# Fixed-point attention: where the value products stand in TensorE's order of work

**Profile.** How to read it: one execution, slowest core, us unless ns; L and a number is a source line. 1 busy time by engine, 2 the same in 40 slices (tenths; PEclk the granted TensorE clock), 3 DMA queues, 4 the chain that set the end, 5 groups by cost and what they waited for, 6 DMA issues and landing times. The chain is left out here.

```text
span 2072.2 us, 46774 instructions
## 1 busy us (share of the span) xinstructions
PE 1797.3 (87%) x16918; PEld 1371.9 (66%) x16918; DVE 1117.7 (54%) x3110; ACT 1075.3 (52%) x2831; POOL 646.0 (31%) x789
## 2 busy tenths in 40 slices
PE   5999999999389988999999996799994699998177
PEld 3677777776277775777777774578772476776177
DVE  4788888877467652222222223466554567665134
ACT  4999999999155553333333332355541344443022
POOL 2666666666422200000000002323313323211545
PEclk9999999999689999999999998799996799997589
DMA  6000000000355520000000002444321443423131
GB/s 205 2 2 2 0 0 0 0 1 1 80 141 132 135 58 1 1 1 1 0 0 0 0 1 93 119 116 101 93 55 45 110 116 88 121 65 113 70 104 54
DMA packets 50197, 115.31 MB, mean 56 GB/s; under 512 B 8232, under 2 KB 41042, under 8 KB 45918
## 3 DMA queue, kind: packets, MB, share of 16 engines
q1 hardware_dynamic: 47210, 106.65, 19.4%
q0 software_dynamic: 2816, 6.37, 0.9%
HBM read 82.38 MB, written 31.13 MB: 55 GB/s over the span
## 5 line engine op out<-in xcount | busy, mean ns | idle before, releaser
L1217 ACT ACTIVATE top_hT<-top_h_ps,L_ffn_b_sb 128x512 f32<-128x512 f32 x256 | 173.6, 687 | 223.6 <-PE top_h_ps L1155 223.1
L1164 PEld LDWEIGHTS top_y_ps<-down_sb,top_hT 128*128 128x128 f32 x2048 | 238.6, 192 | 30.1 <-issue 29.9
L847 ACT ACTIVATE cross_eT<-cross_st_ps 128x512 f32<-128x512 f32 x256 | 153.8, 602 | 192.8 <-PE cross_st_ps L759 191.3
L936 DVE TENSOR_REDUCE cross_nm<-cross_sn_ps 128x4 f32<-128x512 f32 x256 | 171.3, 685 | 131.4 <-PE cross_sn_ps L738 131.0
L1164 PE MATMUL top_y_ps<-down_sb,top_hT 128*128 128x128 f32 x2048 | 238.8, 275 | 0.0
L1155 PE MATMUL top_h_ps<-top_xT,up_sb 128*128 128x512 f32 x512 | 232.4, 597 | 0.0
L1326 DVE SCALAR_TENSOR_TENSOR top_acc<-top_y_ps,top_wt,top_acc 128x128 f32<-128x128 f32 x224 | 63.0, 344 | 310.5 <-PE top_y_ps L1164 310.5
L511 POOL TENSOR_TENSOR a_tw<-a_ex,a_rec 128x512 f32<-128x512 f32 x128 | 142.5, 1134 | 128.6 <-DVE a_rec L458 128.6
L422 DVE SCALAR_TENSOR_TENSOR a_qkv_i<-a_sg,a_qkv_ps 128x512 int32<-128x512 bf16 x192 | 125.0, 678 | 82.7 <-ACT a_sg L352 82.7
L1155 PEld LDWEIGHTS top_h_ps<-top_xT,up_sb 128*128 128x128 f32 x512 | 93.1, 192 | 93.5 <-issue 93.2
L376 ACT ACTIVATE a_ex<-a_dc 128x128 f32<-128x128 f32 x512 | 150.0, 297 | 1.3 <-DVE a_dc L446 1.1
(11 more groups left out here) (293 smaller groups left out, 4115.2 us busy)
## 6 DMA issues: line engine op xcount, KB each, us to landing
cross_qT<-scr_q SPq DMA_DIRECT2D x48, 384.0 KB
local_qT<-scr_q SPq DMA_DIRECT2D x24, 384.0 KB
cross_kT<-scr_k SPq DMA_DIRECT2D x32, 256.0 KB
scr_q<-cross_parts_q SPq DMA_DIRECT2D x16, 384.0 KB, 3.6
scr_k<-cross_parts_k SPq DMA_DIRECT2D x16, 384.0 KB, 7.5
cross_kT<-scr_k SPq DMA_DIRECT2D x16, 384.0 KB
scr_x<-top_blank SPq DMA_DIRECT2D x10, 520.0 KB, 7.4
top_xs<-scr_x SPq DMA_DIRECT2D x10, 520.0 KB, 3.7
```

The source lines that it names most:

```text
L847: nc.scalar.activation(eT[t % 2][:, 4 * c:4 * c + 4, :], st_ps[c % 2][:], ACT.Exp, scale=scale)\
L936: nc.vector.tensor_reduce(nm[:, 4 * c:4 * c + 4], sn_ps[c % 2][:], AX.X, ALU.max, negate=True)\
L1164: m = nc.tensor.matmul(y_ps[e % 2][:, b, :], hT[e % 2][:, c, b * S:(b + 1) * S], w["down"][:, e, c, :], start=(c == 0), stop=(c == FC - 1))
L1217: h = nc.scalar.activation(hT[e % 2][:, c, :], h_ps[c][:], ACT.Relu, bias=w["up_bias"][:, e, c:c + 1])
```

**Timings so far.**

| | us |
|---|---|
| median of 3 runs (2076.28 to 2078.82) | 2078.75 |
| the profiled execution's own time | 2074.02 |
| its span | 2072.2 |
| TensorE products busy, whole span | 1797.3 (87%) |
| VectorE busy | 1117.7 (54%) |
| ScalarE busy | 1075.3 (52%) |
| GpSimd busy | 646.0 (31%) |
| of the 60 us from 300 to 360 us: TensorE, VectorE, ScalarE, GpSimd busy | 57.87, 50.23, 56.59, 38.64 |

**Reference program.**

```python
def make_fxp(x):
    c = CLIP_VAL - EPS
    x = jnp.clip(x, -c, c)
    return jnp.trunc(x * SCALE) / SCALE
...
qkv = jnp.einsum('bnd,ed->bne', x, w_qkv)
q, k, v = (make_fxp(tohd(q)), make_fxp(tohd(k)), make_fxp(tohd(v)))
dots = make_fxp(jnp.einsum('bhnd,bhmd->bhnm', q, k) * scale)
attn = make_fxp(jax.nn.softmax(dots, axis=-1))
out = make_fxp(jnp.einsum('bhnm,bhmd->bhnd', attn, v))
out = make_fxp(jnp.einsum('bne,de->bnd', out, w_proj) + b_proj)
```

**Patch.** In TensorE's list, `av` (lag 12) moves from behind the projection of the values to ahead of the scores. Lags, waits, buffers and the lists of the other engines stay.

```diff
-                pipeline(pe, HP, [(QK, lambda g, hp: qkv(g, hp, 0)), (QK, lambda g, hp: qkv(g, hp, 1)), (TU, turn), (SC, scores),
-                                  (QK, lambda g, hp: qkv(g, hp, 2)), (AV, av), (PR, proj), (QK - 1, ln_turn)])
+                pipeline(pe, HP, [(QK, lambda g, hp: qkv(g, hp, 0)), (QK, lambda g, hp: qkv(g, hp, 1)), (TU, turn), (AV, av), (SC, scores),
+                                  (QK, lambda g, hp: qkv(g, hp, 2)), (PR, proj), (QK - 1, ln_turn)])
```

**Estimate beforehand.** The prediction took a loop through TensorE, ScalarE and VectorE to bound the attention steps: 40 steps at 0.75 us, 30 us, and little more for the others, about 32 us, giving 2111 us, range 2088 to 2130.

**After the run.** New time over old: 1.0221, so slower.

With the change the kernel takes 2123.94 us (median of 4 runs, 2119.8 to 2125.13) against 2077.52 us before (4 runs beside them): ratio 1.0221, 95% interval 1.0203 to 1.0240. It is slower by 46 us. The profiled execution's span grew from 2072.2 to 2123.3 us.

What follows compares the result with a forecast made beforehand.

Steps and rivals of the forecast that it cites:

- this ring: Attention stage: K, transposes, scores on TensorE; signs on ScalarE; score operations and V integer on VectorE; K again; value products join it.
- the wait of the keys' projection: Attention stage, K's load waiting for the V integer: 0.68 and 0.73 us, nearly all hidden, should become open TensorE idleness.
- the growth of a plain step: Attention stage, step without bias product or normalization: should grow by about 0.75 us, from 7.05 to 7.80 us.
- one step of 7.05 us: Attention stage before the change: the step read from 307.46 to 314.51 us, against which the new ring was set.
- the ring, put at 7.80 us: Attention stage after the change: 1.93 to scores, value products 1.02, scores 1.16, signs 0.63, VectorE 3.02, then 0.04 us.
- the 3.02 us of VectorE's chain: VectorE in the attention stage: first score integer to end of the V integer, 311.45 to 314.47 us, taken into the new ring.
- The other steps: Attention steps with a bias product (two in eight) or the normalization (one): little more than the plain steps' 30 us, about 32 in all.
- 40 plain steps: Attention stage: 40 of 64 steps counted as growing by 0.75 us each, 30 us.
- the new slack: Attention steps with bias product or normalization: it swallows their extra TensorE time between V and K.
- what looks like the limit: Attention stage: TensorE looks like the limit, but its order of work is closed by a loop through the other engines.
- the case that TensorE alone sets the step: Attention stage, VectorE's chain early enough: one shape change fewer saves up to 0.17 us a step, 11 us, 2068 us; faster 0.07.

**Why the kernel became slower, and where the prediction held and failed.**

**The main cause.** The change put the value products, 1.02 us of TensorE's work, into a closed ring of waits: projection of the keys, transposes, scores on TensorE; score signs on ScalarE; four score operations and the integer of V on VectorE; and again the projection of the keys, which needs the bank that V's integer empties. The mean step of the attention stage went from 7.62 to 8.37 us, in 64 steps 48 us, and the kernel from 2077.5 to 2123.9 us. Three runs pin it. With the value products moved behind the scores, still beside them, the kernel took 2082.3 us. With TensorE's order left changed and only V's integer taken earlier on VectorE, it took 2081.6 us. With the output projection put where the value products had been put, it took 2130.3 us. So it is the place in the ring that cost the time, and not the shapes or their neighbourhood. In the order of before, the early integer took 2088.0 us against 2075.1, so its cure of the changed order is not a general gain.

**The direction and the mechanism held.** The prediction named this ring, said that the wait of the keys' projection would turn from hidden into open idleness, and forecast a loss of 32 us and a time of 2111 us, range 2088 to 2130. The loss is 46 us and the time 2123.9 us. From 100 to 560 us of the traces the products' wait for the integer rose from 4.3 to 54.5 us.

**The term that was mis-sized is the growth of a plain step, put at 0.75 us.** It is 1.28 us. Of a group of eight steps, five are plain: they carry neither a bias product nor the normalization. In a group around 300 to 400 us, counted from scores to scores, they took 7.05, 7.39, 7.36, 7.04 and 7.44 us before and 8.48, 8.76, 8.63, 8.11 and 8.70 after, means of 7.26 and 8.54. The prediction let one step of 7.05 us stand for all; it is one of the two shortest of the five, 0.2 under their mean. And the ring, put at 7.80 us, took 8.54 in those steps. The two errors partly cancelled, by luck: the ring was put 0.74 us too short and the step of the kernel before 0.21 too short, which leaves 0.53 a step, 21 us in 40 steps.

**What failed inside the ring is the 3.02 us of VectorE's chain, from the first score integer to the end of V's integer.** It was copied from a step of before as if it were a constant. After the change it took 3.28 to 3.93 us in those five plain steps, 3.71 in the mean (3.48 over all steps), because the score clips wait for GpSimd. That is 0.69 of the 0.74 us. In one step GpSimd's conversion of the weights ran from 322.07 to 323.46 us, and VectorE's clip, started at 322.91, ended at 323.73, 0.27 later; 0.43 us is its time alone. With GpSimd's division and conversion cut to a few columns, all clips took 0.43 us, VectorE's chain 2.87, most plain steps 7.72 and the kernel 2089.9 us. (The prediction's ring of 7.80 us held a little of this wait already: the second clip of its step took 0.55 us.) The Trainium skill, in "SBUF — State Buffer", section "SBUF: two separate sides", says of the SBUF ports that VectorE and GpSimd share: "The shared pair is an exclusive lock, not a bandwidth split". The trace agrees: of the 128 clips after the change 108 took more than 0.45 us, and each of these ended 0.27 to 0.29 us after an instruction of GpSimd had ended. How much the kernel before would gain from the same cut was not tried, and its clips waited too (median 0.55 us), so the 34 us between 2123.9 and 2089.9 need not all be new. Each time was taken beside the kernel before, which took 2077.5 and 2075.1 us; against these the loss is 46 us and 15 us. By the steps, longer clips made 0.33 of the 0.75 us that the mean step grew, and the value products, less the slack that they used up, the remaining 0.4.

**The other steps were forecast to add 2 us in all, and taken together they became shorter.** In the same group the two steps with a bias product went from 7.74 and 7.86 to 8.11 each, and the step with the normalization from 9.15 to 8.26 us: together 0.27 less. Five times 1.28 less 0.27 is 6.1 us a group, in eight groups 49 us. The count of 40 plain steps was right, and so was the reason given for the others, that the new slack would swallow their extra TensorE work.

**TensorE was called what looks like the limit before; its time alone did not set the mean step.** In the step of 7.05 us that the prediction read its products were busy throughout, but in the eight steps from there on for 58.9 of 61.0 us. The change did spare TensorE something: from the loads of the V projection to the next group it is 0.89 us now and was 1.09, and from the transposes' loads to the queries' 4.86 against 5.05 (308.53 to 313.39 after, 308.43 to 313.48 before). That is the gain of one change of shape fewer, 0.19 us a step or 12 us in all, close to the 11 us that the prediction named for the case that TensorE alone sets the step. Nothing of it came out, even where the loss was cured: with the value products behind the scores, and with V's integer early, the step stayed at 7.62 us, as before. So another limit lies there. With V's integer early the trace shows it in a plain step of 7.59 us: ScalarE works without a pause from the second half of the exponentials (337.74 us) to the score signs (341.54), VectorE's score operations and V's integer follow up to the second clip, and the next exponentials, which wait for that clip, start at 345.34. That is a second closed ring, through ScalarE and VectorE alone. For the other run and the kernel before it stays open; ScalarE, busy for 340.0 of the 360 us from 120 to 480 in the kernel before, is a likely part of it, by argument only.

**The neighbourhood did not spare the change between the two shapes.** After the change TensorE's weight loads show a hole of 0.17 us ahead of the value products and again ahead of the scores beside them. The Trainium skill, in "TensorEngine Tiling (Array Packing)", section "Tiling Modes", says that changing the tiling mode drains TensorE, and it lists 128 rows by 64 columns and 64 rows by 128 columns as different modes. The trace agrees, with that hole of 0.17 us between the two neighbours, while the loads of the output projection follow those of the V projection, of the same shape, without one.

**What to carry to other kernels.**

Before moving work within one engine's list, follow every bank and buffer round the engines until it comes back to where it started, and add up the ring; work that stood outside it lengthens it once it is put inside and the slack is used up. Then read the whole repeating pattern of steps, not one, and do not carry an operation's duration over as a constant where another engine can make it wait. A hidden wait on the busiest engine is a good place to look first: here it named the ring that the change closed.

**What the runs showed that was not expected.**

A VectorE clip of 128 x 512 from integers to float32 took 0.43 us alone and up to 1.23 us beside GpSimd after the change. Cutting one such wait moved another: with GpSimd's conversion of the weights alone cut, the second clip fell from 0.78 to 0.44 us and the first rose from 0.69 to 0.79. Taking V's integer earlier on VectorE, between the two halves of the scores, gave back 42 us in the changed order (2123.9 to 2081.6) and cost 13 us in the order of before (2075.1 to 2088.0).
